# Layer 1's item sums as two one-pass products of a split tile

**Profiler page.** The page is one execution under the profiler, slowest core; times in us unless marked ns, Lnnn a source line. Parts: engine busy times, 40 slices in busy tenths (PEclk is TensorE's granted clock), DMA queues, the critical chain, the costliest instruction groups (busy, mean ns, idle before and its releaser), DMA issues.

```text
span 1540.3 us, 26383 instructions
## 1 busy us (share of the span) xinstructions
PE 1215.5 (79%) x5148; PEld 779.1 (51%) x5149; DVE 906.5 (59%) x2842; ACT 262.2 (17%) x750; POOL 949.4 (62%) x1014
## 2 busy tenths in 40 slices
PE   0388888888887888788988988988899733999990
PEld 0156655656565666333433333333343533999980
DVE  7555555555555554567777777777777751444433
ACT  0011222122122222110010011011001201443430
POOL 1377777777777776377777777777776273222220
PEclk9979999999999999999999999999999556999995
DMA  7433444434344344477777777777776432222217
GB/s 200 128 112 112 133 132 117 126 119 133 111 131 133 112 131 114 116 209 209 210 209 209 209 210 209 209 209 210 209 209 196 162 133 66 68 75 68 68 59 253
DMA packets 107365, 232.18 MB, mean 151 GB/s; under 512 B 25471, under 2 KB 54930, under 8 KB 107213
## 3 DMA queue, kind: packets, MB, share of 16 engines
q0 software_dynamic: 62016, 187.53, 42.4%
q1 hardware_dynamic: 45324, 44.36, 9.2%
HBM read 204.06 MB, written 28.18 MB: 151 GB/s over the span
## 4 chain that ended last, share of the span: by engine, by line
PE 39%; POOL 21%; issue 17%; DMA 11%; DVE 4%; SPq 3%; DVEq 3%; ACT 0%; POOLq 0%; ACTq 0%
PE bank L585 17%; POOL ring L421 15%; PE bank L749 6%; PE bank L760 6%; PE bank L625 4%; DMA early<-g_d,idx 4%; POOL rows_d L444 3%; POOL early L421 3%; DMA ring<-xn_d,idx 3%; PE bank L610 3%; DMA ring<-g_d,idx 2%; DVEq L921 1%; DVE work L902 1%; SPq L299 1%; DVE late L930 1%
## 5 line engine op out<-in xcount | busy, mean ns | idle before, releaser
L585 PE MATMUL bank<-ring,work 128*128 128x256 f32 (+1 forms) x1332 | 489.7, 481 | 163.9 <-DVE work L902 59.4
L421 POOL DMA_INDIRECT ring<-xn_d,idx x441 | 420.1, 953 | 162.4 <-issue 126.7
L585 PEld LDWEIGHTS bank<-ring,work 128*128 128x128 f32 x1332 | 228.6, 196 | 381.9 <-issue 223.6
L930 DVE TENSOR_TENSOR late<-late,bank 128x512 f32 x441 | 303.1, 687 | 161.9 <-PE bank L585 114.8
L930 DVE TENSOR_TENSOR early<-early,bank 128x256 f32 x441 | 185.7, 421 | 264.5 <-PE bank L585 253.0
L421 POOL DMA_INDIRECT ring<-g_d,idx x225 | 213.4, 948 | 92.0 <-issue 49.4
L902 DVE TENSOR_SCALAR work<-node_id,work 128x128 f32<-128x128 f32 x882 | 267.2, 304 | 0.0
L421 POOL DMA_INDIRECT early<-g_d,idx x216 | 205.0, 949 | 65.8 <-issue 62.1
L585 PE MATMUL bank<-early,work 128*128 128x512 f32 x432 | 224.4, 612 | 11.3 <-DMA early<-g_d,idx 5.8
L451 POOL DMA_INDIRECT y_d<-ring,dest_i x54 | 54.3, 1005 | 162.8 <-DVE ring L1087 160.9
L585 PEld LDWEIGHTS bank<-early,work 128*128 128x128 f32 x432 | 71.1, 188 | 109.9 <-DVE late L930 79.3
(11 more groups left out here) (178 smaller groups left out, 1070.5 us busy)
## 6 DMA issues: line engine op xcount, KB each, us to landing
ring<-xn_d,idx POOLq DMA_INDIRECT x441, 2.8
ring<-rows_d SPq DMA_DIRECT2D x54, 129.0 KB, 2.1
g_d<-hb SPq DMA_DIRECT2D x25, 256.0 KB, 2.2
late<-y_d SPq DMA_DIRECT2D x8, 640.0 KB, 9.0
we<-in_L_ffn_W_dram SPq DMA_DIRECT2D x8, 512.0 KB, 5.2
early<-in_L_ffn_W_dram SPq DMA_DIRECT2D x1, 4096.0 KB, 14.3
ring<-g_d,idx POOLq DMA_INDIRECT x225, 3.7
early<-g_d,idx POOLq DMA_INDIRECT x216, 3.7
```

The lines of the kernel that those rows point to most:

```text
L421: pool.indirect_dma_start(slots[L][s_], None, table[:, :], bass.IndirectOffsetOnAxis(idx[:, s_:s_ + 1], 0)).then_inc(gathered[L][s_], 16)
L585: pe.matmul(banks[s_ % len(banks)][:, 0:W], onehot[:, s_ % U, :], slots[L][s_], start=True, stop=True).then_inc(item_summed[L], 1)
L930: v.tensor_tensor(tile(acc, t), tile(acc, t), sum_bank[L][(s_ + k) % len(sum_bank[L])][:, 0:W], ALU.add).then_inc(item_added[L], 1)
```

**Starting point.**

| | before |
|---|---|
| median of runs | 1541.03 us |
| profiled execution, its span | 1540.3 us |
| TensorE busy | 1215.5 us (79%) |
| VectorE busy | 906.5 us (59%) |
| GpSimd busy | 949.4 us (62%) |
| ScalarE busy | 262.2 us (17%) |
| chain that ended last, by engine | PE 39%, POOL 21%, issue 17%, DMA 11%, DVE 4% |

**Computes.**

```python
def _gin_agg(h, src, dst, eps, n_nodes):
    agg = jax.ops.segment_sum(h[src], dst, num_segments=n_nodes)
    return (1.0 + eps) * h + agg
# x: 3125 x 256 float32; 53125 edges, sorted by dst
h = _gin_agg(layernorm(x), src, dst, eps1, n)      # layer 1: rows of 256
h = relu(relu(h @ W1a + b1a) @ W1b + b1b)          # 256 -> 512 -> 512
h = _gin_agg(h, src, dst, eps2, n) ...             # layer 2, here applied to h @ W2a: rows of 512
# then a residual, a second layernorm, and the best 2 of 8 experts for each node
```

**Patch.** In layer 1 alone, VectorE copies the gathered slot into a float32r tile (`high`, rounded), subtracts that from the slot into a second one (`low`, the rest), and TensorE does two accumulating float32r products with a float32r one-hot. The splits of group g+1 stand on VectorE ahead of the adds of group g. Each subtraction waits for its copy. The three new tiles share the space of the experts' second weights (`we2`), whose loads of 512 KB each now start when all of layer 1's items are summed. Layer 2's items are computed as before.

```diff
+        with ExitStack() as first:
+            high = first.enter_context(nc.sbuf_tensor("high", [P, U, D], F32R))
+            low = first.enter_context(nc.sbuf_tensor("low", [P, U, D], F32R))
+            onehot_r = first.enter_context(nc.sbuf_tensor("onehot_r", [P, U, P], F32R))
         we2 = sb("we2", [P, E, KH, D])
...
                 for q in range(6):
                     put_tile(n * 6 + q, q % 2)
-                    if q % 3 == 2:
-                        sp.dma_start(we2[:, ds(n * 2 + q // 3, 1), :, :].rearrange("p e k n -> p (e k) n"),
-                                     W2[ds(n * 2 + q // 3, 1), :, :].rearrange("e (k p) n -> p (e k) n", p=P)).then_inc(expert2_in, 16)
             put_tile(TILES - 1, 0)
+
+            sp.wait_ge(item_summed[0], ITEMS)
+            for e in range(E):
+                sp.dma_start(we2[:, e, :, :], W2[e, :, :].rearrange("(k p) n -> p k n", p=P)).then_inc(expert2_in, 16)
...
+                if L == 0:
+                    pe.wait_ge(item_split, n * R + (s_ + 1))
+                    pe.matmul(banks[s_ % len(banks)][:, 0:W], onehot_r[:, s_ % U, :], high[:, s_ % U, :], start=True, stop=False)
+                    pe.matmul(banks[s_ % len(banks)][:, 0:W], onehot_r[:, s_ % U, :], low[:, s_ % U, :],
+                              start=False, stop=True).then_inc(item_summed[L], 1)
+                    return
...
+                to = (onehot_r, onehot)[L]
+                ins = v.tensor_scalar(to[:, u, :], node_id[:, :], dst_col[:, ds(i, 1)], None, ALU.is_equal)
...
+            def split(n, s_):
+
+                u, turn = s_ % U, s_ // R
+                v.wait_ge(gathered[0][s_ % R], (n + turn) * 16 + 16)
+                v.tensor_copy(high[:, u, :], slots[0][s_ % R]).then_inc(high_made, 1)
+                v.wait_ge(high_made, n * R + (s_ + 1))
+                v.tensor_tensor(low[:, u, :], slots[0][s_ % R], high[:, u, :].bitcast(F32), ALU.subtract).then_inc(item_split, 1)
...
+                    if L == 0:
+                        for k in range(G, 2 * G):
+                            if more or s_ + k < U:
+                                split(n, s_ + k)
                     v.load(tile_of, tables[0:1, ds(i, G)])
...
+                if L == 0:
+                    for k in range(G):
+                        split(0, k)
```

More of the change, by code:

```diff
@@ L25 @@
 BF16 = mybir.dt.bfloat16
+F32R = mybir.dt.float32r
 I32 = mybir.dt.int32
@@ L222, in gnn_moe_kernel @@
         item_added = [S(f"item_added{L}") for L in range(2)]
+        high_made, item_split = S("high_made"), S("item_split")
         staged = [S(f"staged{L}") for L in range(2)]
@@ L900, in target @@
             def target(L, i, u):
-                ins = v.tensor_scalar(onehot[:, u, :], node_id[:, :], dst_col[:, ds(i, 1)], None, ALU.is_equal)
+                to = (onehot_r, onehot)[L]
+                ins = v.tensor_scalar(to[:, u, :], node_id[:, :], dst_col[:, ds(i, 1)], None, ALU.is_equal)
                 if u % G == G - 1:
```

**After the run.** The kernel now needs 9.8% more time.

The changed kernel takes 1693.4 us (1693.27 to 1693.54, two runs) against 1541.03 us before: a ratio of 1.098, with a 95% interval from 1.095 to 1.101.

A forecast was written before the change was run, and what follows sets the result against it. It took VectorE to replace GpSimd as layer 1's bound: 1541 us before, plus 93 for VectorE's slower items, 35 for stalls on TensorE and 5 for the moved weight load, about 1670 us, range 1620 to 1755.

The forecast's parts named there:

- The direction, and who sets the pace: Layer 1's item stage: pace passes from GpSimd, 1.24 us an item, to VectorE, 1.45; slower by over 2%: chance 0.92.
- The work of the splits: VectorE in layer 1: copy and subtraction add some 0.7 us an item to the 0.69 us of its other work.
- The register load: VectorE in layer 1: register loads at each group raise an item from 1.4 to 1.45 us.
- The stalls on TensorE: Layer 1: a full VectorE can't make up its waits during TensorE's dense steps between items; 30 to 40 us.
- The moved weight load: Layer 2's gathers lose little to the moved weight load of 4 MB: about 5 us.
- The products: TensorE in layer 1: the new products save perhaps 0.3 us an item, off the path.
- The strongest way to the other side: Layer 1: both additions fit VectorE's 264.5 us idle, GpSimd's pace stays, about 1545 us; chance of within 2%: 0.05.

**Why the prediction was right, and where its terms were not.**

**The main cause.** Each split on VectorE waits for its own copy. The wait stops VectorE's instruction queue, so the register load that stands behind the last split (0.74 us for the three tile numbers of a group) can't start before the last copy is done, and it lies open in nearly every group ahead of the first add. VectorE takes 4.72 us a group of three items, above the 3.76 us at which the kernel before ran, set by GpSimd's gathers. Of these 4.72 us the open load is about 0.83: that much longer is the step from the last subtraction's start to the first add's, 1.17 us against 0.34 where no load lies between. Three runs show it. The same operations with the three copies ahead of the three subtractions took 1556.9 us instead of 1693.4. With only the load moved ahead of the last wait the kernel took 1612.1 us, 4.16 us a group. With the load left out and every copy, subtraction and wait kept, a group took 3.87 us, and layer 2's gathers started 128.6 us earlier, of the 150.1 us that the change had cost up to there.

**The direction, and who sets the pace: right.** The prediction said that GpSimd paces layer 1 before, that TensorE's saving is off the path, and that VectorE's two added operations an item make VectorE the slowest. After the change GpSimd waits 146.9 us for VectorE's index copies. With the old products put back and the splits kept, the time stayed at 1693.8 us. The 1693.4 us measured lie within the forecast range of 1620 to 1755, 23 us above its centre of 1670. That it came so close is in part luck: two terms, the register load and the stalls on TensorE below, were wrong in opposite directions.

**The work of the splits: right in size.** It had 0.7 us for a copy and its subtraction; a pair starts 0.67 to 0.74 us after the pair before. It had 0.69 us for the rest of an item, which took some 0.6.

**The register load: the term that was mis-sized.** The prediction gave it 0.05 us an item ("1.45 with register loads at each group"), to a total of 93 us above GpSimd's pace. The load costs about 0.83 us a group, 0.28 us an item. The adds of layer 1 stretched by 140.7 us, not 93. The rows of before did not show the load as such: their idle time of 264.5 us ahead of the adds was nearly all put down to TensorE, while 147 loads with a median of 0.75 us ran in the same stretch, some 78 us of them in that idle time. Idle time of an engine with register loads isn't all free.

**The stalls on TensorE: wrong.** It added 30 to 40 us for VectorE waiting on TensorE between dense steps. After the change VectorE waited 10.2 us in all for TensorE ahead of its adds, since TensorE, waiting 197.6 us for VectorE, had nearly always got ahead. By chance this term covered part of what the load's term lacked.

**The moved weight load: 5 us forecast, nothing seen.** Layer 2's gathers span 552 us in both kernels, though each load of 512 KB took a median of 9.7 us to land instead of 5.2.

**The products: 0.3 us an item forecast as saved, 0.05 at most seen.** In layer 1's gather stretch TensorE was busy for 458.0 us after the change (62 to 743 us) and for 457.1 us before (62 to 613 us). The granted clock was 0.87 and 0.96 there, and putting the old products back into the changed kernel raised the busy time by 22.7 us, 0.05 us an item, at a granted clock of 0.92. This didn't matter to the sum.

**The strongest way to the other side** was that both additions fit into VectorE's idle time, at about 1545 us. The change as written missed it by the open load and the waits; with the copies put first it nearly came true, at 1556.9 us.

The Trainium skill ("Runtime: NRT & Kernel Launch", Instruction fetch mechanics) puts a register load at about 200 ns a register, even in bulk. The trace agrees in kind: 747 ns for three and 2064 ns for nine, 249 and 229 ns each. But every fourth load of nine took 0.85 us, 95 ns each, and there the measurement decides.

**What to carry to other kernels.**

On an in-order engine, ask not only how long added operations take but what their waits hold up in the queue: a wait for the operation just issued keeps everything behind it, register loads above all, from running ahead. Issue the independent operations of a group first and their dependents after, and put register loads ahead of a wait; here the order alone was worth 137 us of 1693. And before counting idle time as room, take out the register loads that already hide in it.

**What the hardware showed unexpectedly.**

A wait for the operation just before it costs time on VectorE. Copies of 0.29 us that don't wait for each other start 0.22 us apart (three in 0.74 us), while a subtraction that waits for such a copy starts 0.32 to 0.39 us after it, 0.03 us behind its end. The Trainium skill ("VectorE: DVE Perf Modes", The DRAIN you can't avoid) measured that a semaphore after each copy costs nothing extra, and adds that an operation that isn't held starts earlier. These rows agree with both: the three copies each signal a semaphore too, and still start before the one ahead of them ends. What gives up about 0.1 us of overlap is the wait.

A register load needs neither an idle VectorE nor finished operations. It ran beside the last copy when it stood ahead of the wait, and beside the subtractions when the copies came first. Its time grows with the number of registers in most cases (747 ns for three, 2064 ns for nine), so that loading nine instead of three at a time saved only 19 us; yet every fourth load of nine, those that begin at a multiple of 36 numbers, took 0.85 us, and why stays open.

A float32r product of 256 columns, one matmul record where a float32 product has two, is quick only in a burst. On TensorE's timeline of the kernel after:

```profile
102.34 0.28 PE L593 MATMUL bank<-high,onehot_r 128*128 128x256 f32 x1
102.46 0.28 PE L594 MATMUL bank<-low,onehot_r 128*128 128x256 f32 x1
...
105.83 0.38 PE L593 MATMUL bank<-high,onehot_r 128*128 128x256 f32 x1 [1.96 <-DVE early L956]
106.05 0.28 PE L594 MATMUL bank<-low,onehot_r 128*128 128x256 f32 x1
106.30 0.38 PE L593 MATMUL bank<-high,onehot_r 128*128 128x256 f32 x1
106.52 0.28 PE L594 MATMUL bank<-low,onehot_r 128*128 128x256 f32 x1
```

At 102.34 us the products start 0.12 us apart, which makes 0.24 us an item; four float32 items of the kernel before took from 97.62 to 99.39 us, 0.44 us each. Where each item first waited for its bank, as from 105.83 us on, an item's second product starts 0.22 us behind its first. The granted clock was 1.00 in both places, so it is not the clock. Why a product behind a wait takes the longer step was not tried, and stays open.
